# Global attention in one launch: scores issued further ahead, a third transpose bank, mask rows spread between chunks

**Trace summary.** The page is one execution under the profiler, slowest core; times in us unless marked ns, Lnnn a source line. Parts: engine busy times, 40 slices in busy tenths (PEclk is TensorE's granted clock), DMA queues, the critical chain, the costliest instruction groups (busy, mean ns, idle before and its releaser), DMA issues. The chain is left out here.

```text
span 3399.3 us, 103004 instructions
## 1 busy us (share of the span) xinstructions
PE 3225.4 (95%) x42016; PEld 2198.2 (65%) x42016; DVE 2963.0 (87%) x5370; ACT 2529.9 (74%) x4368; POOL 2537.7 (75%) x1365
## 2 busy tenths in 40 slices
PE   6999999999999999997897899999999999999997
PEld 3666666666666666664554566666666666666665
DVE  7999999899999899994577899899999999999995
ACT  5777877777878777772576687777777777777773
POOL 7888888888888788880002988888888888888881
PEclk9999999999999999997798999999999999999998
DMA  2110010010010000001000000000000000000000
GB/s 81 50 31 2 21 31 2 21 31 2 21 31 2 20 19 2 2 30 52 1 2 1 2 2 2 33 2 2 33 2 2 33 2 2 34 2 2 2 2 14
DMA packets 31050, 53.30 MB, mean 16 GB/s; under 512 B 11510, under 2 KB 24054, under 8 KB 27254
## 3 DMA queue, kind: packets, MB, share of 16 engines
q1 hardware_dynamic: 30582, 46.71, 4.2%
HBM read 37.26 MB, written 9.44 MB: 14 GB/s over the span
## 5 line engine op out<-in xcount | busy, mean ns | idle before, releaser
L442 POOL TENSOR_TENSOR arena<-arena 128x1024 f32<-128x1024 f32 x384 | 722.8, 1903 | 395.2 <-DVE arena L547 395.2
L435 POOL TENSOR_TENSOR arena<-arena 128x1024 f32<-128x1024 f32 x384 | 906.8, 2361 | 30.6 <-DVE arena L557 0.6
L426 POOL TENSOR_TENSOR arena<-arena 128x1024 f32<-128x1024 f32 x384 | 767.2, 1998 | 47.0 <-ACT arena L793 33.9
L1038 PE MATMUL ps_a<-w_qk,stream 128*128 128x512 f32 x1536 | 755.8, 615 | 13.1 <-DVE arena L557 11.7
L1053 PE MATMUL ps_h<-arena,w_vo 128*128 128x256 f32 x3072 | 729.0, 380 | 12.0 <-DVE arena L547 6.1
L793 ACT ACTIVATE arena<-ps_a 128x512 f32<-128x512 f32 x768 | 419.0, 602 | 312.5 <-PE ps_a L1038 303.2
L1053 PEld LDWEIGHTS ps_h<-arena,w_vo 128*128 128x128 f32 x3072 | 562.0, 191 | 85.7 <-issue 8.0
L557 DVE TENSOR_TENSOR arena<-ps_a,arena 128x1024 f32<-128x1024 f32 x384 | 467.1, 1216 | 48.8 <-ACT arena L793 48.4
L563 DVE TENSOR_REDUCE arena<-arena 128x16 f32<-128x1024 f32 x384 | 462.9, 1205 | 35.9 <-ACT arena L799 35.9
L1031 PE MATMUL ps_t<-ident,arena 128*128 128x128 f32 x3072 | 401.9, 274 | 29.5 <-ACT arena L804 20.6
L799 ACT ACTIVATE arena<-arena 128x1024 f32<-128x1024 f32 x384 | 413.4, 1077 | 8.7 <-ACT arena L793 0.4
(11 more groups left out here) (154 smaller groups left out, 4993.5 us busy)
## 6 DMA issues: line engine op xcount, KB each, us to landing
w_qk<-fWqkv SPq DMA_DIRECT2D x12, 1024.0 KB, 5.3
vo_scr<-w_vo SPq DMA_DIRECT2D x6, 1024.0 KB, 5.5
w_vo<-vo_scr SPq DMA_DIRECT2D x6, 1024.0 KB, 7.3
arena<-fWqkv SPq DMA_DIRECT2D x6, 512.0 KB, 7.8
arena<-fWo SPq DMA_DIRECT2D x6, 512.0 KB, 8.4
w<-fW SPq DMA_DIRECT2D x12, 192.0 KB, 5.9
w<-fW SPq DMA_DIRECT2D x6, 341.0 KB, 3.3
w_scr<-w SPq DMA_DIRECT2D x6, 341.0 KB, 7.5
```

What stands on the lines that cost most here:

```text
L426: pool.tensor_tensor(swapped.rearrange("p (c d) -> p c d", d=DH), raw[n].rearrange("p (c d) -> p c d", d=DH), tab.unsqueeze(1).to_broadcas ...
L435: pool.tensor_tensor(r, r, swapped, ALU.add).then_inc(add_s, 1)
L442: pool.tensor_tensor(r, r, rn[u % 2][:, n * HEADS:(n + 1) * HEADS].unsqueeze(2) .to_broadcast([P, HEADS, DH]), ALU.mult).then_inc(rot_s, 1)
L1038: last = pe.matmul(A[:, n * 512:(n + 1) * 512], stream[:, c0:c0 + P], w_qk[:, u // TILES % 2, off:off + 512], start=True, stop=True)
```

**Old kernel.**

- median of 3 runs: 3415.97 us (3413.2 to 3417.86)
- the profiled execution's own time: 3401.12 us
- its span, first to last instruction: 3399.3 us
- busy: TensorE, VectorE, ScalarE, GpSimd: 3225.4, 2963.0, 2529.9, 2537.7 us
- mean granted TensorE clock: 0.980 of full

**Computes.**

```python
x = x + 0.5 * _L0_ffn_ref(_layernorm(x, axis=-1), ...)
x = x + _L0_attn_ref(_layernorm(x, axis=-1), ...)
x = x + 0.5 * _L0_ffn_ref(_layernorm(x, axis=-1), ...)
```

```python
scores = jnp.einsum('blgd,bmgd->bglm', q, k) * scale
dx_g = dx[:, None, :, :] + windows[None, :, None, None]
win_mask = jnp.where(idx[None, :] < idx[:, None], BIG, dist)
masked = jnp.where(win_mask[None, None] > dx_g, -BIG, scores)
attn = jax.nn.softmax(masked + scores, axis=-1)
out = jnp.einsum('bglm,bmgd->blgd', attn, v).reshape(Bs, Ls, Ds)
```

**Patch.** Scores: in turn `n` TensorE first issues all chunks up to two beyond the last chunk of unit `n - 1` (the two first chunks of unit `n`; from unit 24 on, one of unit `n` and one of unit `n + 1`); then `attend` or the output transpose, then the groups of unit `n - 1` in pairs, with one remaining chunk of unit `n` after each pair as long as there are any. Transposes: the groups go round three banks, the third being the whole of `ps_h1`; a group waits for the copy of the group three before it. The output transpose goes to the upper half of `ps_h0`, whose lower quarter `attend` adds up in; `attend` now waits for the update before it. Mask rows: each of the two heads has two buffers, for even and odd units; the buffers for odd units lie in the tiles of the second stack's layer 1 weights, so these are loaded only behind the last maximum. A unit's mask rows are made between the chunks of the unit before: behind its chunk 1 and 2 where a further chunk follows, else behind its maximum. The update stands behind the first chunk of an even unit.

```diff
--- before.py
+++ after.py
@@ -199,7 +199,8 @@
         g_dist = carve(L)
         g_s = [[carve(L) for _ in range(2)] for _ in range(2)]
         g_pt = [carve(L) for _ in range(GH)]
-        g_mask = [carve(L) for _ in range(2)]
+        g_mask = [[carve(L) for _ in range(2)],
+                  [w_vo[:, 1].rearrange("p h n -> p (h n)"), w_qk[:, 1, :]]]
         g_relu, g_in = g_pt[0], g_pt[1]
         g_xt, g_h = g_s[0][0], g_s[0][1][:, 0:512]
         g_w = carve(D + 3 * D + LEARNED + 1)
@@ -244,6 +245,10 @@
         def s_bank(k, e):
 
             return (A, S)[k % 2][:, e * 512:e * 512 + 512]
+
+        def t_bank(gidx):
+
+            return (T[0], T[1], H[1][:])[gidx % 3]
 
         def start_bank(g):
 
@@ -383,7 +388,7 @@
                 sp.dma_start(dst, src).then_inc(g_win, 16)
             load_qk(0)
             load_folded(0)
-            sp.wait_ge(y2_ps, DUOS)
+            sp.wait_ge(g_nmx, G_UNITS)
             load_qk(1)
             load_folded(1)
             for layer in range(2, DEPTH):
@@ -715,29 +720,6 @@
             dve.wait_ge(g_thr_done, 1)
             keys_and_values(3)
 
-            def mask_rows(n):
-                t, keys = n // 2, L - n // 2 * P
-                for e in range(2):
-                    h = n % 2 * 2 + e
-                    dve.tensor_scalar(g_mask[e][:, 0:keys], g_dist[:, 0:keys], g_thr[:, t, h:h + 1], -BIG,
-                                      ALU.is_gt, ALU.mult).then_inc(g_msk, 1)
-
-            def masked_scores(n):
-                b = n % 2
-                dve.wait_ge(g_msk, 2 * n + 2)
-                if n >= 2:
-                    dve.wait_ge(g_tps, g_groups[n - 2][-1][0] + 1)
-                for k, c, w in g_chunks[n]:
-                    for e in range(2):
-                        cols = slice(c * 512, c * 512 + w)
-                        dve.wait_ge(g_sps, 2 * k + e + 1)
-                        dve.tensor_tensor_reduce(g_s[b][e][:, cols], s_bank(k, e)[:, 0:w], g_mask[e][:, cols],
-                                                 2.0 / float(L) ** 0.5, -3.0e38, ALU.add, ALU.max,
-                                                 g_mx[:, b, e, c:c + 1]).then_inc(g_smx, 1)
-                dve.wait_ge(g_smx, 2 * g_chunks[n][-1][0] + 2)
-                dve.tensor_reduce(g_nm[:, b, :], g_mx[:, b, :, 0:len(g_chunks[n])], AX, ALU.max, negate=True)\
-                   .then_inc(g_nmx, 1)
-
             def update(t):
                 dve.wait_ge(g_ops2, t + 1)
                 b = t % 2
@@ -745,7 +727,7 @@
                 dve.wait_ge(g_rsd, t + 1)
                 for h in range(GH):
                     c = slice(h * GD, (h + 1) * GD)
-                    last = dve.scalar_tensor_tensor(x_res[:, t, c], H[1][:, h * GD:(h + 1) * GD],
+                    last = dve.scalar_tensor_tensor(x_res[:, t, c], H[0][:, W2T + h * GD:W2T + (h + 1) * GD],
                                                     g_rs[:, GH * b + h:GH * b + h + 1], x_res[:, t, c],
                                                     ALU.mult, ALU.add)
                 last.then_inc(g_upd, 1)
@@ -755,15 +737,48 @@
                     dve.wait_ge(g_upd, t + 1)
                     layer_norm_stats(3 + t // 4)
 
-            mask_rows(0)
+            def mask_rows(n, e):
+                t, keys = n // 2, L - n // 2 * P
+                h = n % 2 * 2 + e
+                dve.tensor_scalar(g_mask[n % 2][e][:, 0:keys], g_dist[:, 0:keys], g_thr[:, t, h:h + 1], -BIG,
+                                  ALU.is_gt, ALU.mult).then_inc(g_msk, 1)
+
+            def masked_scores(n):
+                b = n % 2
+                last = len(g_chunks[n]) - 1
+                dve.wait_ge(g_msk, 2 * n + 2)
+                if n >= 2:
+                    dve.wait_ge(g_tps, g_groups[n - 2][-1][0] + 1)
+                for k, c, w in g_chunks[n]:
+                    for e in range(2):
+                        cols = slice(c * 512, c * 512 + w)
+                        dve.wait_ge(g_sps, 2 * k + e + 1)
+                        dve.tensor_tensor_reduce(g_s[b][e][:, cols], s_bank(k, e)[:, 0:w], g_mask[b][e][:, cols],
+                                                 2.0 / float(L) ** 0.5, -3.0e38, ALU.add, ALU.max,
+                                                 g_mx[:, b, e, c:c + 1]).then_inc(g_smx, 1)
+                    if n + 1 < G_UNITS and 1 <= c < last:
+                        mask_rows(n + 1, c - 1)
+                    if c == 0 and last > 0 and n >= 4 and n % 2 == 0:
+                        update((n - 4) // 2)
+                dve.wait_ge(g_smx, 2 * g_chunks[n][-1][0] + 2)
+                dve.tensor_reduce(g_nm[:, b, :], g_mx[:, b, :, 0:len(g_chunks[n])], AX, ALU.max, negate=True)\
+                   .then_inc(g_nmx, 1)
+                if last == 0 and n % 2 == 0:
+                    update((n - 4) // 2)
+                if n + 1 < G_UNITS:
+                    for e in range(max(last - 1, 0), 2):
+                        mask_rows(n + 1, e)
+
+            mask_rows(0, 0)
+            mask_rows(0, 1)
             for g in range(4):
                 values(g)
+            dve.wait_ge(y2_ps, DUOS)
+            dve.wait_ge(fold_out[1], 32 * DEPTH // 2)
             for n in range(G_UNITS + 4):
                 if n < G_UNITS:
                     masked_scores(n)
-                if n + 1 < G_UNITS:
-                    mask_rows(n + 1)
-                if n >= 4 and n % 2 == 0:
+                elif n % 2 == 0:
                     update((n - 4) // 2)
             layer_norm(6)
 
@@ -946,7 +961,7 @@
                     wait(act, g_ops, t)
                     for gidx, e, c, w in g_groups[n - 1]:
                         act.wait_ge(g_tps, gidx + 1)
-                        act.activation(g_pt[2 * pair + e][:, c * 512:c * 512 + w], T[gidx % 2][:, 0:w], ACT.Copy)\
+                        act.activation(g_pt[2 * pair + e][:, c * 512:c * 512 + w], t_bank(gidx)[:, 0:w], ACT.Copy)\
                            .then_inc(g_pt_sb, 1)
                 if n < G_UNITS:
                     t = n // 2
@@ -1282,16 +1297,16 @@
             def transpose_group(n, group):
                 gidx, e, c, w = group
                 pe.wait_ge(g_exp, 2 * n + e + 1)
-                wait(pe, g_pt_sb, gidx - 1)
+                wait(pe, g_pt_sb, gidx - 2)
                 for k in range(w // P):
-                    last = pe.transpose(T[gidx % 2][:, k * P:(k + 1) * P],
+                    last = pe.transpose(t_bank(gidx)[:, k * P:(k + 1) * P],
                                         g_s[n % 2][e][:, c * 512 + k * P:c * 512 + (k + 1) * P], ident[:])
                 last.then_inc(g_tps, 1)
 
             def attend(t):
                 pe.wait_ge(g_pt_sb, g_groups[2 * t + 1][-1][0] + 1)
                 pe.wait_ge(g_zc, 1)
-                wait(pe, g_otsb, t)
+                wait(pe, g_upd, t)
                 for k in range(TILES - t):
                     for h in range(GH):
                         c = slice(h * GD, (h + 1) * GD)
@@ -1299,21 +1314,31 @@
                                          start=(k == 0), stop=(k == TILES - t - 1), skip_group_check=True)
                 last.then_inc(g_ops, 1)
 
+            stream_of_chunks = [(n, chunk) for n in range(G_UNITS) for chunk in g_chunks[n]]
+            issued = 0
             for n in range(G_UNITS + 4):
-                chunks = g_chunks[n] if n < G_UNITS else []
                 groups = g_groups[n - 1] if 1 <= n <= G_UNITS else []
-                for i in range(max(len(chunks), (len(groups) + 1) // 2, 1)):
-                    if i < len(chunks):
-                        scores(n, chunks[i])
-                    if i == 0 and n >= 3 and n % 2 == 1 and (n - 3) // 2 < TILES:
-                        attend((n - 3) // 2)
-                    if i == 0 and n >= 4 and n % 2 == 0:
-                        t = (n - 4) // 2
-                        pe.wait_ge(g_otsb, t + 1)
-                        wait(pe, g_upd, t)
-                        pe.transpose(H[1][:, 0:P], g_ot, ident[:]).then_inc(g_ops2, 1)
-                    for group in groups[2 * i:2 * i + 2]:
+                here = g_chunks[min(n, G_UNITS - 1)][-1][0] + 1
+                ahead = min(g_chunks[n - 1][-1][0] + 3 if n else 2, len(stream_of_chunks)) if n < G_UNITS else issued
+                while issued < ahead:
+                    scores(*stream_of_chunks[issued])
+                    issued += 1
+                if n >= 3 and n % 2 == 1 and (n - 3) // 2 < TILES:
+                    attend((n - 3) // 2)
+                if n >= 4 and n % 2 == 0:
+                    t = (n - 4) // 2
+                    pe.wait_ge(g_otsb, t + 1)
+                    wait(pe, g_upd, t)
+                    pe.transpose(H[0][:, W2T:W2T + P], g_ot, ident[:]).then_inc(g_ops2, 1)
+                for i in range(0, len(groups), 2):
+                    for group in groups[i:i + 2]:
                         transpose_group(n - 1, group)
+                    if issued < here:
```

(5 more changed lines are left out.)

**After the run.** The kernel now needs 0.6% less time.

| | before | after |
|---|---|---|
| median of 4 runs beside each other | 3414.59 us (3410.22 to 3417.86) | 3391.89 us (3389.44 to 3395.77) |
| the profiled execution's own time | 3401.12 us | 3389.85 us |
| its span | 3399.3 us | 3388.0 us |
| the stage: global attention, from the first scores to the last of the eight transposes into `ps_t` with which stack 2 begins | 221.6 us | 204.9 us |
| mean granted TensorE clock in the span | 0.980 | 0.980 |

A second job gave 3394.20 against 3415.32, ratio 0.9926 (0.9905 to 0.9947).

What follows compares the result with a forecast made beforehand. TensorE was taken as the bound nearly everywhere, with only its idle time to win. Terms 9.2 + 2.0 + 1.0 - 1.0 - 1.0 = 10.2, so 10 us off the median 3415.97: 3406 us, range 3398 to 3414.

Steps and rivals of the forecast that it cites:

- Two chunks of scores ahead: Global attention: a second chunk of scores ahead of the transposes removes most of TensorE's waits for exponentials, gain 9.2 us.
- the same 10 us: The gain forecast for the profiled execution (3401.12 to 3391), taken equally off the median of the runs, 3415.97 us.
- Three banks: gain 2.0: Transposes: a third bank removes most of TensorE's 2.6 us of waits for copies, gain 2.0 us.
- Update: nothing: The update, moved behind the first chunk of an even unit, costs nothing; in the last two tiles at most 0.9 us.
- Mask rows: nothing: Mask rows made between chunks of the unit before cost nothing at full clock, covered by VectorE's 59.8 us of waits.
- a late maximum as the rival: Rival: mask rows and updates ahead of the maxima delay the exponentials, 11 us slower, 3427 us; chance 0.10.
- Start: gain 1.0: Units 0 and 1, half clock: a further chunk fills TensorE's waits despite a later first maximum, gain 1.0 us.
- The clock: cost 1.0: First product with the values, taken as what lets the clock rise, stands behind one chunk more: cost 1.0 us.
- the third rival: Unit 0's last transposes, back to back, let the clock rise sooner near 1640 us: 3396 us, chance 0.10.
- the sign named for it: Sign that the forecast is wrong: a half-clock stretch that ends before the first product with the values.
- VectorE late: cost 1.0: Late in the stage, 1800 to 1820 us, VectorE nears full load and its order of work shows: cost 1.0 us.
- the stage is the same in both: Claim that the global attention stage matches in the profiled execution and the median, 14.85 us apart, so 10 us applies to both.

Runs made afterwards that it cites:

- e1: The kernel before, unchanged, run and profiled again: 3411.89 us, ratio 1.0001.
- e3: The kernel before with only VectorE's order changed (mask rows between chunks in two buffers per head, update behind the first chunk): 3425.38 us, ratio 1.0032.
- e4: The kernel before with only the third transpose bank added, output transpose in `ps_h0`, the product with the values waiting for the update: 3437.18 us, ratio 1.0063.
- e7: The kernel before with eight matmuls of 512 columns that nothing reads added around unit 0: 3408.27 us, ratio 0.9984.
- e12: The changed kernel with TensorE waiting, in six turns, for the exponentials of both heads ahead of the first group: 3410.16 us, ratio 0.9988.
- e2: The kernel before with only TensorE's order of scores changed; two transpose banks, mask rows and update as before: 3399.27 us, ratio 0.9950.
- e5: The changed kernel without the third transpose bank: 3404.80 us, ratio 0.9966.
- e6: The changed kernel with both mask rows back behind the maximum, one buffer per head: 3388.24 us, ratio 0.9923.
- e8: The changed kernel with eight matmuls of 512 columns that nothing reads added around unit 0: 3381.35 us, ratio 0.9904.
- e11: The changed kernel, unchanged, run again: 3394.20 us, ratio 0.9926.
- e9: The kernel of e6 with the update also back behind the mask rows: 3387.91 us, ratio 0.9916.

**Why the prediction was wrong in size.**

The direction and the main mechanism were right; the sum was half of what came. The step that failed is the frame of the sum: that what can be won is TensorE's idle time alone, with its work as it was; that a wait is worth its length; and that the stage of the one execution I read is the stage of the median. Even with every term at its upper bound the sum came to 15.9 us, so terms were missing and not only mis-sized. By its own steps:

- *Two chunks of scores ahead: gain 9.2.* Right as far as it went: 13.3 - 2.7 = 10.6 us of waits went. Two things in it were left out:
  - **A wait on TensorE costs more than it lasts.** I priced the waits at their length. The dips in e1, e3, e4, e7 and e12, eleven in all, each begin in a TensorE wait of 1.08 to 2.10 us or up to 1.6 us behind its end; e12 put 9.6 us of such waits back and lost 16.0. With two chunks ahead and no wait put back (after, e2, e5, e6, e8 to e11), TensorE had no wait over 0.8 us between the first transposes and the last units, and no dip there. Not every such wait is followed by one: of 31 waits of 1.08 us or more at full clock in the stages of those five runs and of the first profile, eleven are. The execution that I read had none, and took 3401.12 us, less than each of before's 83 later runs (3402.8 to 3427.6). Taking the gain off the median, "the same 10 us", left out what other executions pay for the same waits in clock: in e1 the one dip makes most of the 4.4 us by which its stage is longer (226.0 and 221.6).
  - **Two chunks in a row cost less than two apart.** Behind the start of the first product TensorE spent 61.9 us on 67 chunks before and 56.1 on 66 after (start of each chunk to the start of what follows, waits of over 0.15 us left out); less the 1.06 of the one chunk that moved ahead of it, 4.7 us were saved in work that I had taken as fixed. A chunk of 512 followed by another took 0.96 and not 1.06, and the second is shorter too. In e2, whose waits behind the first product did not shrink (14.0 to 15.8 us), the same sum is 55.8 us, and its stage was 217.6, 4.0 less than in the first profile and 8.4 less than in e1; what the rest of its 13 us is, its one trace can't say.
- *Three banks: gain 2.0.* The waits for copies went from 2.6 to 1.3 us (under 1 was the sign named). But the term hung on the others: without the third bank they would have been 12.4 (e5), and alone it cost 22 us (e4). "Update: nothing" held with the scores ahead, and it held there with the update in its old place too (e9), so the reason given, that the update had moved, was not needed.
- *Mask rows: nothing, with a late maximum as the rival.* In the change's order, nothing that the runs can tell, or a little worse (e6, e9: 3388 against 3392 to 3394, intervals overlapping). In the old order that rival is real: three waits 0.6 us longer, 3.2 us of waits more in sum, two dips, and the kernel slower (e3).
- *Start: gain 1.0.* From the first scores to the first product 41.3 us became 39.3, with one chunk more in it; part of that is clock.
- *The clock: cost 1.0.* Wrong in sign. I took the first product with the values as what lets it rise; here it rose 1.7 us ahead of that product, behind transposes standing back to back, 34.1 us after it had fallen and not 41.0. The order of scores alone does this (e2). Counted from the first scores, the clock was back after 44.0 to 46.8 us in the old order (before, e1, e3, e4) and after 37.4 to 37.9 in after, e2, e6 and e11; in e5, e9 and e12 it was back after 20.2 to 23.6, behind unit 0's last transposes. That is the mechanism of the third rival, and the sign named for it, a stretch that ends before the first product, came. At which of the two places it rises the order does not settle: after and e11 have the code of e12 up to there.
- *VectorE late: cost 1.0.* About its size: TensorE's waits for score banks behind 1790 us are 0.48 + 0.21 = 0.7 us. The rest of the 3.3 lies elsewhere: 1.3 us in unit 0 (0.6 before) and 1.2 between 1729 and 1780.

The account for the two profiled executions: 7.0 us less of waits behind the start of the first product (14.0 to 7.0), 5.8 less for scores, 1.2 for that product itself at full clock (4.95 to 3.70), some 0.5 for transposes, 2.1 ahead of it: 16.6 of the stage's 221.6 - 204.9 = 16.7. Behind the stage 4.2 us were lost in code that is the same (1558.8 and 1563.0 us from the stage's end to the end of the span), and ahead of it 1.2, so 11.3 in all. The forecast for this execution, 3391, was met (3389.85) by luck: the stage gave 16.7 us and not 10, and 5.4 were lost outside it.

Those 4.2 us are not the change's: the first profile has the shortest such stretch of all fourteen (1558.8 to 1565.5), and e1, the same kernel, took 1563.1. Two executions nearer the medians say more. e1 (3416.12) and e11 (3394.57) differ by 21.6 us, and the stage makes 226.0 - 204.9 = 21.1 of it. So "the stage is the same in both" was wrong by 4.4 of the 15.0 us between the first profile and e1; the other 10.6 lie outside the stage (6.3 ahead of it, 4.3 behind).

Over 66 runs of before, time and mean clock go together, 2.25 us for each 0.001; the change's first four runs had 0.9787 against 0.9763 in those 66, which by that slope, an estimate, stands for 5.4 of the 22.7 us. It overlaps with the stage's 16.7, whose first half-clock stretch became 6.9 us shorter. That the 5.4 us are dips that no longer come fits e12, but the single runs have no trace in which they could be counted.

The rule that would have warned me stands in the Trainium skill ("TensorE: Matmul & The Clock Gate", the section on a second failure mode, psum-queue depth-cycling): short idle times of TensorE between groups of matmuls can make its clock fall and rise again. This case's traces agree, with the eleven dips, though 20 of the 31 waits had none behind them. The rule that I weighed instead, the Trainium skill's "TensorE: Matmul & The Clock Gate", Part 1 on the HAM clock gate, by which sustained activity releases the throttle, they don't bear out as it stands: after the change TensorE was busy for 21.60 of 21.60 us at a granted 0.50.

What stays open: which of the old order's waits is followed by a dip and which isn't, and at which of the two places the clock comes back in the new order.

**What to carry to other kernels.**

Where its clock can fall, price a wait on TensorE at more than its length, and look at several executions' clocks before you subtract a gain from a median, since one execution without dips hides that cost. A change of order is judged as a whole: the third bank lost 22 us alone and won some 10 to 13 behind the new order of scores, while moving the mask rows and the update gave nothing that the runs can tell. Count a TensorE instruction by what stands behind it, not by one duration.

**What the runs showed of the hardware that I had not expected.**

- At half clock TensorE stayed there while it was busy without a gap: 21.60 of 21.60 us after the change, 17.10 of 17.10 in e7. The rise came behind transposes back to back or in the product with the values.
- In a wait of 1.08 us the clock fell for 10.2 us (e1), behind one of 1.66 for 17.1 (e7); the same wait of 1.08 in the first profile had no fall.
- The same code came back to full clock 37.6, 37.5 or 23.6 us behind the first scores (after, e11, e12).
- Matmuls of 512 columns that nothing reads, added to the changed kernel, made it 10.5 us faster (3391.89 to 3381.35), with a mean clock of its runs of 0.983 where the change's was 0.979.
